# Weight loads moved to SyncE's queue in pieces, the first rotary swap made by TensorE, and reordered steps around the two first MLPs

## The diff under test

All weights except the first ones go to SyncE's queue: after the swaps of item m it waits for the scores of item m-1 and then issues one piece (256 KB or so). The 576 KB, 512 KB and 1024 KB loads are cut into two or four pieces. Item 0 has no swap transfer: TensorE fills the exchanged q and k itself with a weight whose columns are exchanged on the host (`wswap`, 128 KB, one more load), and VectorE makes both products and the sum of item 0. Context statistics move behind that. Around slots 28 to 30 and in layer 1's slots 5 to 8 the orders of steps on three engines change.

```diff
 # SyncE
+            def loads(s):
+                if s <= 4:
+                    load(wqkv[:, s + 3, :], wqkv_in[:, s + 3, :], ld_wqkv[s + 3])
+                elif s == 5:
+                    load(ctxT[:, :, :], ctxT_in.rearrange("d (h t) -> d h t", h=2), ld_ctxT)
+                elif s <= 7:
+                    part = (slice(4 * P, len(SQ) * P), slice(0, 4 * P))[s - 6]
+                    load(wsq[:, part], wsq_in[:, part], ld_sq)
+                elif s <= 9:
+                    part = slice((4 * s - 30) * P, (4 * s - 26) * P)
+                    load(wmod[:, part], wmod_in[:, part], ld_mod[1])
+                elif s <= 17:
+                    load(wqkv[:, s - 2, :], wqkv_in[:, s - 2, :], ld_wqkv[s - 2])
+                elif s <= 21:
+                    part = slice((s - 18) * BANK, (s - 17) * BANK)
+                    load(wff[:, part], wff_in[:, part], ld_ff)
...
             load_x(0)
             sp.dma_start(wqkv[:, 0, :], wqkv_in[:, 0, :]).then_inc(ld_wqkv[0], 16)
+            sp.dma_start(wswap[:, :], wswap_in).then_inc(ld_swap, 16)
             load_x(1)
             sp.dma_start(ctx[:, :, :], ctx_in.rearrange("b t d -> t b d")).then_inc(ld_ctx, 16)
-            swap(0)
+            swap(1)
             sp.wait_ge(row_part, 5)
             for j in range(3):
                 sp.dma_start(parts_row[j:j + 1, :], parts[:, j, :]).then_inc(row_moved, 16)
-            for m in range(1, ITEMS):
+            sp.wait_ge(rope_sin[1], 1)
+            loads(0)
+            for m in range(2, ITEMS):
                 swap(m)
+                if m <= 22:
+                    sp.wait_ge(scores[0], m)
+                    loads(m - 1)
 # GpSimd
-            def loads(s):
-
-                if -1 <= s < 12:
-                    load_wqkv(s + 4)
...
-                loads(s)
                 background0(s)
 # ScalarE
+                if s == 28:
+                    scale_shift(2, 0, O)
                 if s == 31:
                     evacuate_proj("q", 0)
                 exp0(s, 1)
...
-                if s == 28:
-                    scale_shift(2, 0, O)
                 if s == 30:
                     scale_shift(3, 0, X)
...
+                if s == 6:
+                    scale_shift(3, 1, Y)
                 if s < ITEMS and s != 5:
                     exp1(s, 1)
 # VectorE
+            def first_rope(f):
+
+                dve.wait_ge(first_swap[f], 1)
+                nc.vector.tensor_tensor(four(swp[:, 0, f, :]), four(S[f][:, :]), sin[f], ALU.mult).then_inc(first_sin[f], 1)
+                rope_cosine(0, f)
+                rope_sum(0, f)
+
             def l0_slot(s):
-                if s >= 1:
+                if s >= 1 and s != 30:
                     normalise(s - 1, 1)
...
                 if s >= 1:
                     copy_T0(s - 1)
-                if s >= 0:
-                    normalise(s, 0)
                 shift0(s)
+                if s == 30:
+                    ln_normalise(3, 0)
+                    rope_sum(31, 0)
+                normalise(s, 0)
...
                 if s == 29:
                     rope_cosine(ITEMS - 1, 1)
+                    normalise(29, 1)
                     residual(2, 0, O, acc_done[0], 1)
...
+                if s == RUN:
+                    divide(0)
...
-                if s == 5:
-                    divide(0)
...
             dve.wait_ge(ld_tab, 16)
-            rope_cosine(0, 0)
-            for s in range(-1, ITEMS):
+            first_rope(1)
+            first_rope(0)
+            context_stats(0)
+            context_stats(1)
+            rope_cosine(1, 0)
+            for s in range(ITEMS):
                 l0_slot(s)
 # TensorE
+            def fill_swapped(f):
+
+                mm(S[f][:, :], wswap[:, f * P:(f + 1) * P], hT[:, 0, :], True, True).then_inc(first_swap[f], 1)
+
+            def first_fills():
+                wait_hT(0, 0)
+                pe.wait_ge(ld_wqkv[0], 16)
+                pe.wait_ge(ld_swap, 16)
+                fill_swapped(1)
+                fill(0, 1)
+                fill_swapped(0)
+                fill(0, 0)
+                fill(0, 2)
+                fill(1, 0)
+                fill(1, 1)
...
+                if s == 30:
+                    prob_values(29)
                 if s != 29:
                     background0(s)
...
-                if s >= 30:
+                if s == 31:
                     prob_values(s - 1)
...
                 if g == 0:
-                    pe.wait_ge(gelu_done, FF + 2)
+                    pe.wait_ge(proj_out, AT["q", 1] + 1)
...
+                if s == RUN:
+                    turn_back(0)
...
-                    if s == e + (8 if run else 5):
+                    if run and s == e + 8:
                         turn_back(2 * run)
```

More of the change, by code:

```diff
@@ L62, in copied_by_act, with swaps, build @@
     return s < RUN or s % RUN in (0, 2, 4)
-def build(nc, small_in, x_in, ctx_in, ctxT_in, wqkv_in, wmod_in, wsq_in, wff_in, row_in, out):
+def swaps(m):
+    return (m + 1) // 2
+def build(nc, small_in, x_in, ctx_in, ctxT_in, wqkv_in, wswap_in, wmod_in, wsq_in, wff_in, row_in, out):
     es = ExitStack()
@@ L92, in build @@
         wqkv = sb("wqkv", [P, 2 * RUN, 4 * P])
+        wswap = sb("wswap", [P, 2 * P])
         wmod = sb("wmod", [P, NMOD * P])
@@ L163, in build @@
             sem(f"ld_{name}") for name in ("small", "tab", "rows", "ctx", "ctxT", "sq", "ff"))
-        ld_mod = pair("ld_mod")
+        ld_mod, ld_swap = pair("ld_mod"), sem("ld_swap")
         ld_wqkv = [sem(f"ld_wqkv{i}") for i in range(2 * RUN)]
@@ L172, in build @@
             pair(name) for name in ("ln_mv", "ln_rstd", "ln_xn", "ln_xn_dve", "ln_T", "ln_h", "ln_h_dve", "x_sum", "acc_done"))
-        filled, raw_out, rope_cos, rope_sin, roped = (
-            pair(name) for name in ("filled", "raw_out", "rope_cos", "rope_sin", "roped"))
+        filled, raw_out, rope_cos, rope_sin, roped, first_swap, first_sin = (
+            pair(name) for name in ("filled", "raw_out", "rope_cos", "rope_sin", "roped", "first_swap", "first_sin"))
         swapped = [pair(f"swapped_{name}") for name in ("q", "k")]
@@ L208, in swap @@
                 for f in range(2):
-                    sp.wait_ge(raw_out[f], m + 1)
+                    sp.wait_ge(raw_out[f], m)
                     if m >= 2:
@@ L213, in swap, with load @@
                         sp.dma_start(swp[e:P:2, m % 2, f, :], raw[1 - e:P:2, m % 2, f, :]).then_inc(swapped[f][m % 2], 16)
+            def load(dst, src, done):
+                sp.dma_start(dst, src).then_inc(done, 16)
+            def loads(s):
[14 more added lines that the diff above has]
+                    load(wff[:, part], wff_in[:, part], ld_ff)
             load_x(0)
             sp.dma_start(wqkv[:, 0, :], wqkv_in[:, 0, :]).then_inc(ld_wqkv[0], 16)
+            sp.dma_start(wswap[:, :], wswap_in).then_inc(ld_swap, 16)
             load_x(1)
             sp.dma_start(ctx[:, :, :], ctx_in.rearrange("b t d -> t b d")).then_inc(ld_ctx, 16)
-            swap(0)
+            swap(1)
             sp.wait_ge(row_part, 5)
@@ L282, in rope_sine @@
             def rope_sine(m, f):
-                pool.wait_ge(swapped[f][m % 2], 32 * (m // 2 + 1))
+                pool.wait_ge(swapped[f][m % 2], 32 * swaps(m))
                 nc.gpsimd.tensor_tensor(four(swp[:, m % 2, f, :]), four(swp[:, m % 2, f, :]), sin[f], ALU.mult).then_inc(
@@ L319, in l0_slot @@
                     pool.wait_ge(scores[0], s + 1)
-                if s + 1 < ITEMS - 1:
+                if 1 <= s + 1 < ITEMS - 1:
                     rope_sine(s + 1, 0)
                     rope_sine(s + 1, 1)
-                loads(s)
                 background0(s)
@@ L399, in evacuate_raw @@
                 act.wait_ge(filled[f], m + 1)
-                if m >= 2:
-                    act.wait_ge(swapped[f][m % 2], 32 * (m // 2))
+                if m >= 3:
+                    act.wait_ge(swapped[f][m % 2], 32 * swaps(m - 2))
                 nc.scalar.activation(raw[:, m % 2, f, :], (X, Y)[f][:, :], ACT.Copy).then_inc(raw_out[f], 1)
@@ L460, in l0_slot @@
             def l0_slot(s):
[L461 to L465, removed]
                 if s >= 2:
@@ L470, in l0_slot @@
                 exp0(s, 0)
+                if s == 0:
+                    evacuate_v(1)
                 if s + 2 < ITEMS:
                     evacuate_raw(s + 2, 0)
+                if s == 28:
+                    scale_shift(2, 0, O)
                 if s == 31:
@@ L563, in background1 @@
                         evacuate_attention(run)
-                if s in (3, 6):
-                    scale_shift(2 if s == 3 else 3, 1, Y)
+                if s == 3:
+                    scale_shift(2, 1, Y)
                 if s == 4:
@@ L597, in _ @@
             scale_shift(0, 0, T[0])
-            for s in range(-2, ITEMS):
+            evacuate_v(0)
+            evacuate_raw(1, 0)
+            evacuate_raw(1, 1)
+            for s in range(ITEMS):
                 l0_slot(s)
```

(64 more changed lines are left out.)

## The computation

```python
# layer 0: 16 heads of 64, rotary positions
attn_in = adaln(x, cond, ln1, g1, b1)
x = attn(attn_in, attn_in, sa_wq, sa_wkv, sa_wo, sa_bo) + x      # items 0..15
cross_in = adaln(x, cond, ln1, g1, b1)
x = attn(cross_in, ln(context), ca_wq, ca_wkv, ca_wo, ca_bo) + x # items 16..31
h = gelu(adaln(x, cond, ln2, g2, b2) @ ff_w1 + ff_b1)
x = h @ ff_w2 + ff_b2 + x
#   attn:  q = rope(heads(xq @ wq)); k = rope(heads(c @ wk)); v = heads(c @ wv)
#          softmax(q k^T / 8) v @ wo + bo
#   rope:  re = xe*cos - xo*sin;  ro = xe*sin + xo*cos   (even and odd channels)
# layer 1: 16 heads of 8, no rotary positions, modulated by silu(cond) @ W_ada + b_ada
x = x + attend(q, k, v of modulate(ln(x))) @ W_proj + b_proj
x = x + attend(modulate(ln(x)) @ W_q, ctx1 @ W_k, ctx1 @ W_v) @ W_out + b_out
x = x + gelu_tanh(modulate(ln(x)) @ W_fc1 + b_fc1) @ W_fc2 + b_fc2
```

## Baseline

| | before |
|---|---|
| median of 3 runs | 410.18 us (409.72 to 411.91) |
| profiled execution, its own time | 409.6 us |
| its span | 407.5 us |
| granted clock of TensorE, mean | 0.996 |
| TensorE matmuls busy | 380.4 us (93%) |
| VectorE busy | 321.4 us (79%) |
| ScalarE busy | 297.8 us (73%) |
| GpSimd busy | 153.9 us (38%) |
| swap transfers, 128 of 128 KB | 2.1 us each from issue to landing |
| wqkv loads on GpSimd's queue, 13 of 256 KB | 3.4 us each from issue to landing |

### Profiler output for the unedited kernel

How to read it: one execution, slowest core, us unless ns; L and a number is a source line. 1 busy time by engine, 2 the same in 40 slices (tenths; PEclk the granted TensorE clock), 3 DMA queues, 4 the chain that set the end, 5 groups by cost and what they waited for, 6 DMA issues and landing times. The chain is left out here.

```text
span 407.5 us, 9917 instructions
## 1 busy us (share of the span) xinstructions
PE 380.4 (93%) x3600; PEld 286.3 (70%) x3600; DVE 321.4 (79%) x700; ACT 297.8 (73%) x1033; POOL 153.9 (38%) x145
## 2 busy tenths in 40 slices
PE   7689998999989999999999898989899999999997
PEld 3456676776767877777777667775777777787664
DVE  4799999889898898998898857764658878888740
ACT  2367687787786786887878894679579787987832
POOL 4565445442652432634244425330246530202010
PEclk9989999999999999999999999999999999999999
DMA  6234524323324122122221110000000000000001
GB/s 215 90 117 138 187 86 155 130 82 129 104 74 185 53 80 79 53 77 80 80 77 66 72 47 27 2 2 1 2 2 2 2 2 3 2 2 2 2 0 51
DMA packets 15970, 26.08 MB, mean 64 GB/s; under 512 B 3598, under 2 KB 5908, under 8 KB 15796
## 3 DMA queue, kind: packets, MB, share of 16 engines
q1 hardware_dynamic: 13588, 18.49, 12.7%
q0 software_dynamic: 1616, 5.97, 4.9%
q10 hardware_dynamic: 720, 1.00, 0.8%
HBM read 8.15 MB, written 0.52 MB: 21 GB/s over the span
## 5 line engine op out<-in xcount | busy, mean ns | idle before, releaser
L284 POOL TENSOR_TENSOR swp<-swp,small 128x512 f32<-128x512 f32 x64 | 82.2, 1297 | 121.5 <-PE bank L917 77.2
L411 ACT ACTIVATE prob<-bank,nmax 128x128 f32<-128x128 f32 x256 | 91.2, 390 | 4.1 <-DVE nmax L693 4.1
L506 ACT ACTIVATE raw<-bank,nmax 128x128 f32<-128x128 f32 x256 | 72.7, 390 | 13.7 <-DVE nmax L799 13.4
L411 ACT ACTIVATION_READ_ACCUMULATOR prob<-bank,nmax 128x1 f32 x256 | 59.1, 231 | 0.0
L799 DVE TENSOR_REDUCE nmax<-bank 128x4 f32<-128x512 f32 x64 | 41.2, 684 | 17.8 <-PE bank L917 17.8
L693 DVE TENSOR_REDUCE nmax<-bank 128x4 f32<-128x512 f32 x64 | 41.2, 685 | 16.9 <-PE bank L917 16.9
L917 PE MATMUL bank<-hT,wqkv 128*128 128x512 f32 x96 | 49.9, 606 | 1.1 <-ACT hT L393 1.1
L700 DVE TENSOR_TENSOR prob<-prob,rz 128x512 f32<-128x512 f32 x64 | 48.7, 762 | 2.2
L417 ACT ACTIVATE probT<-bank 128x512 f32<-128x512 f32 x32 | 19.1, 597 | 40.3 <-PE bank L1004 40.3
L239 POOL TENSOR_TENSOR rstd<-vare,neg_half 128x4 f32<-128x4 f32 x12 | 12.4, 1032 | 95.0 <-DVE vare L628 94.9
L1004 PEld LDWEIGHTS bank<-small,prob 128*128 128x128 f32 x256 | 28.8, 140 | 26.3 <-DVE prob L700 15.0
(11 more groups left out here) (113 smaller groups left out, 643.3 us busy)
## 6 DMA issues: line engine op xcount, KB each, us to landing
swp<-raw SPq DMA_DIRECT2D x128, 128.0 KB, 2.1
wqkv<-in_wqkv POOLq DMA_DIRECT2D x13, 256.0 KB, 3.4
wff<-in_wff POOLq DMA_DIRECT2D x1, 1024.0 KB, 5.9
wsq<-in_wsq POOLq DMA_DIRECT2D x1, 576.0 KB, 5.8
x<-in_x SPq DMA_DIRECT2D x2, 256.0 KB, 4.6
wqkv<-in_wqkv ACTq DMA_DIRECT2D x2, 256.0 KB, 6.0
wmod<-in_wmod POOLq DMA_DIRECT2D x1, 512.0 KB, 4.2
ctx<-in_ctx SPq DMA_DIRECT2D x1, 384.0 KB, 7.2
```

The lines of the kernel that those rows point to most:

```text
L284: nc.gpsimd.tensor_tensor(four(swp[:, m % 2, f, :]), four(swp[:, m % 2, f, :]), sin[f], ALU.mult).then_inc(rope_sin[f], 1)
L411: last = nc.scalar.activation(prob[:, hh, bcols(u)], S[hh][:, bcols(u)], ACT.Exp, bias=nmax[:, s % 2, hh, u:u + 1], accum_out=zsum[:, s % ...
L506: last = nc.scalar.activation(prob1[:, s % 2, hh, bcols(u)], score_bank(s, hh)[:, bcols(u)], ACT.Exp, bias=nmax[:, s % 2, hh, u:u + 1])
```

## On the chip

New time over old: 0.9847, so faster.

The kernel with the change takes 404.21 us (median of 4 runs, 404.0 to 404.85). The kernel before took 410.38 us in the same comparison. The ratio is 0.9847, with a 95% interval of 0.9817 to 0.9877: 6.2 us less.

The account below looks back on a forecast made before the run. TensorE was taken to bound the kernel, busy nine tenths of the span or more. Gains of 1.6 (start), 0.8 (items 28 to 30), 0.8 (second layer) and 0.5 us (loads) sum to 3.7: 410.2 to 406.5 us, range 403.5 to 409.5.

Parts of the forecast that it names:

- The start: Item 0: swap made by two more TensorE fills, first scores 2.6 us earlier, some lost again; 1.6 us net gain.
- VectorE's six passes: Item 0's start: six passes of about 0.7 us each behind the statistics, putting the first scores near 16.3 us.
- the loss behind them: Behind item 0's first scores: context statistics and a cosine delay the first row maximum, losing about 1 us again.
- The orders: New step orders: 0.8 us gain around items 28 to 30 and 0.8 us in the second layer.
- The two waits of 0.62 and 0.67 us: Around items 28 to 30: TensorE's waits ahead of the norm's transposes and the next scores; 0.8 us gain counted.
- the wait of 1.18 us: Second layer: turning the first group back three slots later removes this wait on ScalarE's copy; 0.8 us gain counted.
- The loads: Weight pieces moved off mostly idle GpSimd: removes no TensorE wait the trace shows; 0.5 us gain counted.
- The strongest way to the other side: Pieces on SyncE's queue delay swap transfers, sines and sums in some twenty slots, 0.2 us each: 4 us, about 411 us.

## Review

### Why the prediction was right in the time, and which of its terms were wrong

The prediction was 406.5 us with a range of 403.5 to 409.5, and the kernel took 404.21 us. It forecast 3.7 us of gain and 6.2 us came.

**The main cause.** The gain is time in which TensorE no longer waits (27.1 us of the span before, 21.3 after, with 380.4 and 381.1 us of busy time), and it comes from three parts. On the kernel before, the new start alone gave 1.6 us (ratio 0.9962), the weight loads on SyncE's queue alone 3.0 us (0.9927), and the new orders of steps alone 2.75 us (0.9933). The product of the three would be 0.9823, and the whole is 0.9847. With the loads put back on GpSimd's queue in the changed kernel the ratio was 0.9894, so on top of the other two they are worth 1.9 us. That the loads overlap with the rest is likely from the first slot, which the loads alone shorten from 7.04 to 6.19 us, while with the new start it stays at 6.98. By the times it isn't shown, since 0.9823 lies inside the interval of the whole (0.9817 to 0.9877).

**The start: predicted 1.6 us, measured 1.6 us (0.8 to 2.3), with two misses that cancelled.** The prediction counted the first scores 2.6 us earlier (16.3 us), once VectorE's six passes were done, and 1 us of that lost again behind them. VectorE was done at 15.85 us, about as counted. But TensorE was then busy with the fills of the next item, and the first scores started at 17.09 us; they had stood at 18.99. From the first norm's transposes to these scores, which leaves out what varies ahead of them, the new start saves 1.64 us (8.43 in place of 10.07). Nothing of it was lost by item 3. So the path to the first scores was mis-sized by 1 us, and the loss behind them by as much the other way: that the sum came out is luck.

**The orders: predicted 1.6 us, measured 2.75 us (1.8 to 3.6).** The two waits of 0.62 and 0.67 us around items 29 to 31 went, and the wait of 1.18 us ahead of the first turned-back group of the second layer went. About half of the latter was given back to the norm chain as expected (slot 5 of layer 1 gains 1.83 us, 0.85 us is left by slot 9). The prediction missed that the same reordering, the norm's scaling ahead of the product of the probabilities, also acts in slot 28, where TensorE had waited 0.74 us on that scaling, and in slot 13 (8.24 to 7.89 us). In the trace with the orders alone, slots 13 and 28 to 30 and the second layer give 2.2 us together, which lies inside the interval.

**The loads: predicted 0.5 us, measured 3.0 us alone (1.9 to 4.1) and 1.9 us in place.** This is the step that failed. The prediction said that moving the loads removes no wait of TensorE that the trace shows, as GpSimd is idle for most of a slot. The idle time was there, but GpSimd's starting times set how long VectorE's operations take. In each slot SyncE's queue writes q and k back with even and odd partitions exchanged (the swap transfers), GpSimd multiplies them by the sines of the rotary positions, and VectorE adds the result to its own cosine products.

VectorE's operations with both inputs in SBUF, the large on-chip memory (the product that scales the probabilities, and this sum), take 0.69 us when GpSimd is quiet. When one starts while a sine runs on GpSimd it ends about 0.55 us behind that sine. In slot 14 of the kernel before, the second sine ended at 128.45 us and the product that started at 127.24 took 1.76 us. TensorE then waited 0.59 us for it. VectorE's cosine products, which read one input from PSUM, where TensorE writes, took 0.69 us at most, with or without a sine beside them. By the Trainium skill (SBUF — State Buffer, section "SBUF: two separate sides"), VectorE and GpSimd share one pair of ports as an exclusive lock, and whichever starts first holds it for its whole instruction, a GpSimd operation that reads SBUF against a VectorE operation with two SBUF inputs. The trace agrees, with 1.76 against 0.69 us.

That GpSimd's time counts although it is idle for 62% of the span is shown by two kernels. With the same pieces at the same moments but issued by GpSimd ahead of its sines (0.6 us each), the swap transfers landed as early as with SyncE's loads, and the gain was nil (ratio 1.001). With the real loads on SyncE and 22 tiny ones on GpSimd ahead of the sines, it was nearly nil (0.9988). The mean product took 811 and 821 ns in these two kernels, 746 with the loads alone moved.

In the kernel before, the issues stood behind the sines, and in each slot GpSimd stood idle for 2.1 us or more between the issue and the next sine. So no issue held up a sine there. What the trace leaves as the cause is that the swap transfers landed late. Of those issued before 170 us, 18 of 88 took over 3 us, against 9 of 88 with the loads alone moved and 5 of 86 after. With the loads put back into the changed kernel it was 18 of 86 again. How the late landings come to 3.0 us is shown in part only. The products and sums together took 93.3 us of VectorE's time before, 91.9 with the loads alone moved, 96.1 and 95.1 in the two kernels with issues ahead of the sines, and 91.8 after. The loads alone thus took 1.4 us off them. In the changed kernel the products alone were no shorter than before (773 ns in place of 762 on average); the sums were (700 in place of 737).

By the Trainium skill (DMA: Bandwidth & Descriptors, section "Issuing engine by pattern"), plain loads belong on SyncE, whose path is generally faster than GpSimd's. Here the landings bear that out only weakly: a 256 KB load landed in 3.4 us (median) from GpSimd's queue before and in 3.0 us from SyncE's after, but in 3.1 us from GpSimd's queue with the new pieces and moments.

**The strongest way to the other side** was that pieces on SyncE's queue hold up the swaps behind them, for about 411 us. It did not happen: the median swap landed in 2.0 us after and 2.1 before. Even with each piece issued right between an item's two swaps the kernel gained 2.05 us (408.42 us).

**What stays open.** A kernel with late landings and no issues on GpSimd was not had, so their price is known by difference alone: the 0.6% of the tiny issues taken off the ratio of 1.001 leaves 0.995, some 2 us (an estimate, 0.5 to 3.7). GpSimd's waits for the swaps do not measure it: they were 43.9 us in all before, 36.4 with the loads alone moved and 32.7 after, but 15.0 and 14.3 in the two kernels without a gain, whose sines start later. Why transfers that share the DMA engines with a load of GpSimd's queue landed later before isn't shown; with other pieces and moments on that queue they did not. Single traces tell little of one part: the short slot 14 is also there with the new start alone, the first norm's transposes start up to 0.8 us earlier or later, and in two of the traces a stretch at a granted clock of 0.50 to 0.58 cost a slot 1.0 us. The traces of before and after told 1.5 us for the loads where ten launches told 3.0.

### What to carry to other kernels

An idle engine can still cost time by when it works. Where VectorE's operations with two SBUF inputs share the time with GpSimd's, look in the timeline for copies of one operation that took longer than the shortest of its group, and ask what moves GpSimd's start. Issue plain loads from SyncE, and count an issue on GpSimd (0.6 us) as work on its path when something waits behind it. Do not assign a slot that changed between two traces to one part of a change before a kernel with that part alone, and one without it, have been looked at.

### What the runs showed of the hardware that was not expected

- A product of 0.69 us took up to 1.76 us beside GpSimd's sines, while reductions and cosine products that read PSUM did not change (685 and 681 ns).
- A product that started while a sine ran ended 0.54 to 0.56 us behind the end of that sine, in all ten kernels and wherever in the sine it had started. The sums of the rotation did the same.
- The issue of a weight load on GpSimd's queue took 0.53 to 0.67 us whatever it moved: 0.64 us for one of 1024 KB. For 22 loads of 4 KB it was 0.59 us on average.
- A piece of 256 KB issued on SyncE's queue between two swap transfers left the swaps beside it at 2.25 us on average, where those beside a load from GpSimd's queue took 2.90 us before and 2.23 us with the new pieces and moments.
- With the 1024 KB load cut in four on GpSimd's queue, the slot that had waited for it was 0.81 us shorter and the next 0.90 us longer.
- Fills that take 1.02 us took 1.85 us at a granted clock of 0.57, behind a wait of 2.84 us, and TensorE's next work waited for VectorE all the same. In two other traces such a stretch met a slot in which no wait followed, and cost it 1.0 us.
